# Seam between the output projection and the feed-forward stage: last slice of the down weights in another order, the transform behind the projection, the second block's weights loaded early

**Profile.** One profiled execution on the slowest core, in us unless ns is written; L12 is line 12 of the kernel. 1 busy time (PEld: TensorE's weight loads), 2 busy tenths in 40 slices (PEclk: granted clock), 3 DMA queues, 4 the chain that ended last, 5 costly groups with the idle time before them and its releaser, 6 DMA issues.

```text
span 2382.7 us, 32802 instructions
## 1 busy us (share of the span) xinstructions
PE 2265.4 (95%) x10209; PEld 1826.7 (77%) x10209; DVE 1841.2 (77%) x2446; ACT 1274.9 (54%) x2281; POOL 1139.2 (48%) x1002
## 2 busy tenths in 40 slices
PE   6999999999999995899999899999999999999997
PEld 5778777787877773687777678778877887788885
DVE  6877786868687774687888787887888788878876
ACT  5666666767676663333344355454545544454542
POOL 4677676768676773455544733321342134303310
PEclk9999999999999998899999999999999999999999
DMA  4010110201020104767677441323222322222312
GB/s 147 36 68 35 67 61 36 71 32 65 35 71 35 62 36 151 290 236 254 239 242 250 157 144 60 120 75 111 82 91 93 111 84 94 88 76 84 102 59 93
DMA packets 132588, 252.81 MB, mean 106 GB/s; under 512 B 44304, under 2 KB 45200, under 8 KB 122768
## 3 DMA queue, kind: packets, MB, share of 16 engines
q1 hardware_dynamic: 132496, 251.66, 31.2%
HBM read 188.18 MB, written 63.44 MB: 106 GB/s over the span
## 4 chain that ended last, share of the span: by engine, by line
PE 33%; issue 12%; POOL 7%; DVE 6%; ACT 2%; DMA 1%; POOLq 0%; SPq 0%; ACTq 0%; DVEq 0%
PE pb L825 20%; PE pb L838 12%; POOL fa L1329 1%; POOL rstd L1312 1%; POOL fb L1329 1%; POOL fb L1330 1%; DVE thb L1252 1%; POOL fb L1321 1%; POOL fa L1330 1%; ACT wch L988 1%; DVE hl L1250 1%; PE pb L794 1%; DVE gb L1248 0%; DVE wcl L1170 0%; DVE tha L1244 0%
## 5 line engine op out<-in xcount | busy, mean ns | idle before, releaser
L825 PE MATMUL pb<-xch,wch 128*128 128x512 f32 x896 | 352.0, 393 | 18.6 <-ACT u L1026 13.9
L825 PE MATMUL pb<-xch,wcl 128*128 128x512 f32 x896 | 349.8, 390 | 0.0
L825 PE MATMUL pb<-xcl,wch 128*128 128x512 f32 x896 | 349.8, 390 | 0.0
L1355 POOL TENSOR_TENSOR wcs<-wcr 128x256 f32<-128x256 f32 x64 | 70.9, 1108 | 545.7 <-DVE wcl L1170 539.8
L473 POOL TENSOR_TENSOR tb<-tb,sinb 128x512 f32<-128x512 f32 x160 | 221.8, 1387 | 96.9 <-ACT tb L339 96.0
L794 PE MATMUL pb<-woh,oh 128*128 128x512 f32 x512 | 204.7, 400 | 30.4 <-DVE ol L1132 30.4
L825 PEld LDWEIGHTS pb<-xch,wch 128*128 128x128 f32 x896 | 168.8, 188 | 62.2 <-ACT u L1026 21.5
L256 PE MATMUL pj<-xh,wqh 128*128 128x512 f32 x512 | 204.2, 399 | 4.6 <-DVE Kf L417 2.2
L838 PE MATMUL pb<-wdh,hh 128*128 128x512 f32 x512 | 200.6, 392 | 5.1 <-DVE hl L1294 3.2
L476 POOL TENSOR_TENSOR Ql<-tb,Qh 128x512 fp32r<-128x512 f32 x128 | 171.0, 1338 | 69.8 <-ACT Qh L348 69.7
L794 PE MATMUL pb<-woh,ol 128*128 128x512 f32 x512 | 201.9, 394 | 0.0
(11 more groups left out here) (178 smaller groups left out, 5903.7 us busy)
## 6 DMA issues: line engine op xcount, KB each, us to landing
num_scratch<-no SPq DMA_DIRECT2D x128, 256.0 KB, 2.4
nt<-num_scratch SPq DMA_DIRECT2D x32, 1024.0 KB, 5.4
rb<-rden_scratch SPq DMA_DIRECT2D x32, 1024.0 KB, 6.4
wdr<-wd_scratch SPq DMA_DIRECT2D x128, 256.0 KB, 3.2
wcr<-in_wg SPq DMA_DIRECT2D x64, 256.0 KB, 2.8
wcr<-in_wu SPq DMA_DIRECT2D x64, 256.0 KB, 3.1
xst<-in_xT SPq DMA_DIRECT2D x34, 256.0 KB, 3.7
xr<-in_x SPq DMA_DIRECT2D x32, 256.0 KB, 5.6
```

What stands on the lines that cost most here:

```text
L825: last = nc.tensor.matmul(bank[:, :], a[n % 2][:, w, c, :], b[i][:, c, :], start=(start and k == 0), stop=(k == 5), skip_group_check=True)
L1355: nc.gpsimd.tensor_tensor(sum_w(1), raw_w(n, "u0"), raw_w(n, "u1"), ALU.add).then_inc(w_sum, 1)
```

**Timings so far.**

- time, median of 3 runs: 2383.94 us (2383.73 to 2385.55)
- profiled execution, own time: 2384.5 us
- its span in the trace: 2382.7 us
- mean granted TensorE clock: 0.985 of full
- TensorE busy: 2265.4 us, 95% of the span
- VectorE busy: 1841.2 us, 77%
- ScalarE busy: 1274.9 us, 54%
- GpSimd busy: 1139.2 us, 48%

**Task.**

```python
# attention part: causal linear attention with elu + 1 features, then the output projection
num, den = scan_over_tokens(qf, kf, v)              # running state k v^T and running sum of k
y  = (num / (den + 1e-6)).reshape(T, 2048) @ Wo.T
x1 = layernorm(x + y)
# feed-forward part; fwht is the normalized Walsh-Hadamard transform
u    = fwht(x1 * SU_ug) / 64
up   = u @ W_up.T   * (Wscale_ug[:2048] * 64)
gate = u @ W_gate.T * (Wscale_ug[2048:] * 64)
h    = fwht(silu(gate) * up * SU_dp) / 64
out  = layernorm(x1 + h @ W_down.T * (Wscale_dp * 64))
```

**Change tried.**

- The last slice's split into `fh`, `fl` (`fold_hi(LAST)`) goes ahead of the slice before's `fold_out` in step 30 of ScalarE's stream. Its matmuls (`fold(LAST)`) go from after head 4 of step 31 to after head 9, with one wait more.
- In step 31 the `transform` of the group before goes from after head 14 to behind the whole step.
- `store_down` of slice 6 is issued in step 30 instead of step 31.
- `load_weights(1)`, the weights of block 1, is issued in step 29 behind the GpSimd sums of the last slice, instead of after the whole projection. Its buffer moves from an offset inside `woh` to that of `scb` and `da`; the first two `wdr` buffers take the offset inside `woh`, so their loads now wait for `y_done`.

```diff
--- before.py
+++ after.py
@@ -608,9 +608,9 @@
 
         wh = [at(k, f"wch{i}", [P, NP, KB, P], F32R) for i, k in enumerate((96, 4))]
         wl = [at(k, f"wcl{i}", [P, NP, KB, P], F32R) for i, k in enumerate((64, 11))]
-        wr = [at(k, f"wcr{i}", [P, 2, DC, P]) for i, k in enumerate((88, 0))]
+        wr = [at(k, f"wcr{i}", [P, 2, DC, P]) for i, k in enumerate((88, 84))]
         ws = at(92, "wcs", [P, 4, KB, P])
-        wdr = [at(k, f"wdr{i}", [P, D]) for i, k in enumerate((84, 86, 154))]
+        wdr = [at(k, f"wdr{i}", [P, D]) for i, k in enumerate((0, 2, 154))]
         wdh, wdl = [at(72 + 4 * i, f"wdh{i}", [P, D], F32R) for i in range(2)], [at(74 + 4 * i, f"wdl{i}", [P, D], F32R) for i in range(2)]
         hb = [at(200 + 2 * f if f < 4 else 18 + 2 * (f - 4) if f < 6 else 180 + 2 * (f - 6), f"hb{f}", [P, MT])
               for f in range(FB)]
@@ -773,6 +773,8 @@
 
             def fold(q):
                 pe.wait_ge(f_lo, q + 1)
+                if isinstance(q, int) and q == LAST:
+                    pe.wait_ge(f_w, q)
                 pe.wait_ge(had_free, (LAST - 1) * DC if isinstance(q, int) and q == LAST else q * DC)
                 for i in range(2):
                     b = slice(i * FB // 2, (i + 1) * FB // 2)
@@ -797,11 +799,13 @@
                         transposes(1 - s, n - 1, at - 1)
                     if h == 12 and j == 1 and at >= NCH:
                         fold(m - 1)
-                    if h == 4 and at == NC - 1:
+                    if h == 9 and at == NC - 1:
                         fold(LAST)
-                    if h == 14 and j == 3 and at >= NCH:
+                    if h == 14 and j == 3 and NCH <= at < NC - 1:
                         transform(m - 1, False)
                 last.then_inc(y_done, 1)
+                if at == NC - 1:
+                    transform(m - 1, False)
 
             pe.wait_ge(mat_in, 32)
             pe.wait_ge(had_ready, 1)
@@ -963,12 +967,14 @@
                     columns(s, 0, n - 2, m * 4 - 2)
                 if at >= 1 and (j != 1 or at == 1):
                     columns(1 - s, (j - 1) % NCH, n - 1, None)
+                if at == NC - 2:
+                    fold_hi(LAST)
                 if j == 2 and at >= NCH:
                     fold_out(m - 1)
                     split(m - 1)
                 if j == 3 and at >= NCH:
                     evict(m - 1)
-                if j == (2 if at + NCH >= NC else 3):
+                if j == 3 and at < NC - 1:
                     fold_hi(m)
                 if at == NC - 2:
                     for i in (0, 2, 1):
@@ -1422,6 +1428,8 @@
                 if at == NC - 3:
                     sp.wait_ge(o_lo, NC - 1)
                     load_weights(0)
+                    sp.wait_ge(f_step, LAST * 10 + 10)
+                    load_weights(1)
                     sp.dma_start(sg[:, :], wsg).then_inc(csc_in, 16)
                     sp.dma_start(su2[:, :], wsu).then_inc(csc_in, 16)
                     sp.wait_ge(o_done, NC)
@@ -1438,8 +1446,11 @@
                     if at + NCH < NC:
                         cols = slice((m + 1) * QC, (m + 2) * QC) if isinstance(m, int) else bass.ds(m * QC + QC, QC)
                         sp.dma_start(fa[:, :, :], wd[:, :, cols]).then_inc(f_in, 16)
+                if at == NC - 2:
+                    store_down(m - 1)
                 if j == 3 and at >= NCH:
-                    store_down(m - 1)
+                    if at != NC - 1:
+                        store_down(m - 1)
                     sp.wait_ge(had_free, m * DC)
                     sp.dma_start(x2_d[m - 1], x2[:, :, :]).then_inc(x2_out, 16)
 
@@ -1501,14 +1512,13 @@
             sp.wait_ge(o_lo, 1)
             load_numerators(0, 2)
             steps(sp, step)
-            sp.wait_ge(y_done, NC)
-            load_weights(1)
             sp.wait_ge(x1_ready, NC)
             sp.dma_start(x1_v[NC - 1], x1[1][:, :]).then_inc(x1_out[1], 16)
             store_down(LAST)
             sp.wait_ge(f_out, 16 * NM)
             for i in range(2):
                 sp.wait_ge(x1_out[i], NM * 32)
+            sp.wait_ge(y_done, NC)
             for k in range(WDS):
                 load_down(k)
             load_weights(2)
```

**After the run.** Run time stayed within half a per cent, down by 0.25%.

The changed kernel takes 2378.17 us (median of 11 runs, 2376.68 to 2382.23) against 2385.51 us (11 runs) for the kernel before; the ratio is 0.9975 (95% interval 0.9965 to 0.9984). So it is faster by about a quarter of a per cent, 4 to 8 us; the two medians lie 7.3 us apart, inside that interval.

What follows compares the result with a forecast made beforehand. TensorE was taken to bound the kernel, waiting in the seam on other streams' order; 3.2 + 4.2 - 1.0 + 5.8 = 12.2 us, less 1.7 us for unseen waits, gave 2373.4 us, range 2370 to 2379.

Steps and rivals of the forecast that it cites:

- The early weights: Block 1: GpSimd's sums start near 1371, so the 3.06 us wait and 2.8 us of slow matmuls go: 5.8 us.
- the column splits: Block 0 comes a little too early for VectorE's column splits: 1 us given back.
- The fold: Last fold: its 3.56 us wait goes, about 4 us comes at the transposes, which start 3.2 us sooner.
- The transform: Before the transform: early store readies ScalarE's last copy by about 1363, so the 4.23 us wait goes: 4.2 us.
- What later blocks keep: Blocks after the seam: TensorE-bound, they should keep the whole gain.
- the store's term: At the transform: store of the slice before goes early, ScalarE's copy no longer sits 10.20 us behind it: 4.2 us.

**Why the direction was right and the size twice too big.**

The main cause of the measured gain is one moved instruction: the store of the folded slice 6, issued in step 30 instead of step 31. The gain is read over the seam, from ScalarE's copy of the numerators of step 31 (`oh<-nt`) to its first copy of block 3 (`p<-pb`), in one trace of each kernel. Put alone into the kernel before, the early store shortened the seam from 83.06 to 76.37 us, 6.69 us, and the kernel took 2378.7 us (ratio 0.9974, interval 0.9964 to 0.9984); the whole change shortened it by 5.52 us (ratio 0.9975, 0.9965 to 0.9984). With the store put back late and the rest of the change kept, the seam was 82.93 us, 0.13 us under the kernel before (ratio 0.9991, 0.9981 to 1.0). What it removes can be read in ScalarE's copy and the issuing stream of SyncE in the kernel before:

```profile
1347.07 3.40 ACT L941 ACTIVATE fo<-pb,sdc 128x64 f32<-128x64 f32 x16
...
1345.34 17.41 SPq L1435 DMA_DIRECT2D x_scratch<-x  x2
1362.80 0.60 SPq L1412 DMA_DIRECT2D wd_scratch<-fo  x1
```

The slice was ready when ScalarE ended its copy (1347.07 + 3.40 = 1350.5 us), but the store stood in the stream behind a store of normalized rows that could be issued only at 1362.4. ScalarE could not overwrite `fo` until the store had landed, TensorE's transform waited for that copy, and its matmuls then ran at the lower clock (granted 0.60 from 1370.5 to 1374 us). In the changed kernel the same store went out at 1352.67 and nobody waited for it.

The prediction summed four terms to 12.2 us and took 1.7 off. Against the traces:

| up to | forecast gain | changed kernel | early store alone |
|---|---|---|---|
| the transposes of step 31 | 3.2 us | 28.40 - 27.23 = 1.17 us | 28.40 - 28.52 = -0.12 us |
| the first product of block 0 | 7.4 us | 38.81 - 34.01 = 4.80 us | 38.81 - 32.86 = 5.95 us |
| ScalarE's first copy of block 3 | 12.2 us | 83.06 - 77.54 = 5.52 us | 83.06 - 76.37 = 6.69 us |

- **The early weights** are the term that was most mis-sized. The prediction gave blocks 0 to 2 a gain of 5.8 us for a wait of 3.06 us that goes and the slow matmuls behind it, less 1.0 us for the column splits: 4.8 us. Measured from the first product of block 0 on: 5.52 - 4.80 = 0.72 us, and the early store without the early weights gave the same, 6.69 - 5.95 = 0.74 us. The wait and the slow matmuls did go, but the slow matmuls had cost about 1.7 us and not 2.8: the kernel before started 14 of them from 1390.58 to 1395.22 us, 4.64 us where steps of 0.23 us take 3.0. Block 0 gave back about 1.5 us, as its waits for VectorE grew, one of them from 0.32 to 1.62 us.

  Only block 1's weights were early. Those of block 2 still wait in SyncE's stream for the last slice to be stored, and the sums of them began 2.5 us sooner in the seam (53.30 us against 55.81 us) while block 1's first copy came 6.65 us sooner. GpSimd waited 10.89 us for them, and from block 1's to block 3's first copy 5.52 - 6.65 = -1.13 us was given back. TensorE had waits of 0.54, 0.95 and 0.40 us in blocks 1 and 2 that the kernel before doesn't have there; that the weights of block 2 caused these is argued, not shown by a run.

  With the columns' loads ahead of the early weights the seam took 75.81 us, and with the weights late and the columns early 77.96 us, so early weights are worth 2.15 us; their place ahead of the column loads cost 77.54 - 75.81 = 1.73 us of that. The prediction priced the new wait in SyncE's stream at nothing.
- **The fold** was read as a wait that moves: the prediction saw that taking away the 3.56 us would bring a new wait at the transposes, about 4 us, and it was 5.28 us. The step that failed is VectorE reaching the residual add 1.2 us sooner. It reached it 0.76 us later in the seam. Its three weight splits did begin 1.2 us sooner, but they took 6.10 us against 4.15, as two of them and not one ran beside GpSimd's column sums: the split of the summed weights, 128x1024, took 3.40 us against 1.21. The last of these column sums ended 22.69 us into the seam against 21.33, since its loads stood behind the early weights. With the old order of the slice put back into the changed kernel the seam was 78.20 us. So the new order is worth 2.2 us at the transposes and 0.66 us by block 3, not 3.2. With VectorE's residual add put ahead of the splits the seam was 75.60 us, 1.94 us less than in the changed kernel.
- **The transform** was right in mechanism: a store stuck in the stream, a copy behind it, the transform behind the copy. That its size came near (4.2 us forecast, 4.80 - 1.17 = 3.63 us measured) is luck, as two omissions nearly cancel. The 4.2 us were the wait alone; with the early store alone the stretch from the transposes to the first product of block 0 fell from 10.41 to 4.34 us, 6.07 us, the wait and the slow matmuls behind it. In the changed kernel the stretch took 6.78 us, 2.44 us more than that, for the matmuls behind the new wait at the transposes ran slow. The prediction foresaw this wait and said that slow matmuls follow one, yet put them at nothing here.
- **What later blocks keep**: all of it, as forecast. The lead was 4.35 us at block 3 and 4.33 us at block 63.

Two terms share a slip: the fold and the early weights were priced as if the other streams would hold their old times, and a stream that starts earlier met another engine's work. The direction was right because the store's term was; the rest of the change added nothing to it, and as far as one trace of each shows it cost 6.69 - 5.52 = 1.17 us.

What stays open: how the 2.15 us for early weights divide between the wait at block 1 and the slow clock. With the early store alone the wait of 3 us at block 1 went too, as GpSimd's first sum for that block took 1.04 us and not 5.12 beside VectorE's splits; why it found its place between them there, and not with the weights loaded late in the changed kernel (3.98 us), no run isolates. The timed medians can't rank the kernels within a microsecond or two; that ranking rests on one trace of each.

**To carry to other kernels.**

Look in the issuing stream for a store that is ready long before it is issued: the wait that it causes is shown at an engine two steps further on (here ScalarE, for a DMA, then TensorE, for ScalarE), and moving one line may be worth more than reordering the engines' work. When a load is moved forward in an in-order stream, price what it now stands ahead of, and ask whether the loads after it moved too. When a wait at the bottleneck is removed, find which engine's work comes next on its path and whether that engine shares anything with one that is now busy at the same time.

**What the runs showed of the hardware.**

In these traces VectorE's subtraction of two SBUF tiles waits out a GpSimd sum of two SBUF tiles that is under way. In the kernel before GpSimd's column sums had ended at 1357.25 us and the split of 128x1024 from 1357.72 on took 1.21 us:

```profile
1357.72 1.21 DVE L1170 TENSOR_TENSOR wcl<-wcs,wch 128x1024 fp32r<-128x1024 f32 x1
...
1353.89 3.36 POOL L1373 TENSOR_TENSOR xct<-xcr,xct 128x1024 f32<-128x1024 f32 x1
```

In the changed kernel the two overlapped:

```profile
1357.46 3.40 DVE L1176 TENSOR_TENSOR wcl<-wcs,wch 128x1024 fp32r<-128x1024 f32 x1
...
1356.95 2.83 POOL L1379 TENSOR_TENSOR xct<-xcr,xct 128x1024 f32<-128x1024 f32 x1
```

GpSimd's sum ended at 1359.78 and the split at 1360.86, 1.08 us behind it, about its own length alone. With the column loads first the same pair ended at 1359.15 and 1360.24, 1.09 us apart. The Trainium skill, page "SBUF — State Buffer", section "Who interferes with whom", says that a VectorE instruction with two SBUF inputs contends with a GpSimd instruction that reads SBUF, and that the lock on what they share is exclusive; the traces agree, with these 1.08 and 1.09 us.

It goes the other way too. In the kernel before GpSimd's first sum for block 1, 128x256, started at 1380.66 beside VectorE's column and weight splits and took 5.12 us; it ended at 1385.78, 0.59 us after the last of these splits, and the sum of the same size behind it took 0.72 us. With the weights of block 1 loaded late in the changed kernel the same sum took 3.98 us and ended again 0.59 us after the splits.

TensorE's clock fell after the waits of 3.56, 4.23 and 3.06 us in the kernel before and of 5.28 us in the changed one. Stretches of the kernel before and of the changed kernel (start:end, length, busy TensorE, granted clock, DMA share, GB/s; the second with weight loads, VectorE, ScalarE and GpSimd between):

```profile
1351.50:1355.00 3.50, 0.01 (x1) 0.88 0.00 0
1355.00:1358.00 3.00, 2.94 (x7) 0.50 0.00 0
```

```profile
1358.80:1364.30 5.50, 0.23 (x2) 0.00 (x0) 4.62 (x8) 2.53 (x13) 1.53 (x2) 0.85 0.00 0
1364.30:1369.00 4.70, 4.68 (x13) 3.90 (x14) 4.70 (x3) 1.14 (x4) 2.46 (x1) 0.50 0.15 56
```

The granted clock was 0.50 behind both of these waits, 1.2 of 2.4 GHz. In the changed kernel most of the nine matmuls of the last three heads started 0.43 us apart there, against 0.23. With the old order of the slice put back the transposes came 2.2 us later, but the transform at the same time (31.96 us into the seam against 31.98), so the slow matmuls behind the 5.28 us wait ate what the new order had gained.
